# A two-layer graph kernel: more output units held back, larger adds, messages spread over more units, norm moved to VectorE

## The diff under test

- All units are now 1024 nodes in 16-row chunks cut in two, 98 in all; out is written past row N up to whole chunks.
- 62 units are kept instead of 49. 14 of them lie in a tile `places` that earlier stages use for buffers (`got`, `work`, `upto`, `vals` and others); 12 units instead of 25 stay in the ring.
- Kept and last units are added in pairs, 4 KB to a row and 512 KB to a transfer: 37 adds instead of 74.
- The 49 message batches are spread over 61 units (five units to about four batches) from unit 21 on.
- 27 batches are gathered before the scatters instead of 30; unit inputs are loaded 6 units ahead instead of 8.
- The norm of a unit moves from ScalarE (eight activations with relu) to VectorE (eight tensor_scalar); relu comes in ScalarE's copy of the transposed tile.

```diff
+UNITS = 2 * (FULL + 1)
 DIRECT = 24
-KEPT = ROUNDS
-LAST = UNITS + 1 - DIRECT - KEPT
+PLACES = 14
+KEPT = ROUNDS - 1 + PLACES
+LAST = UNITS - DIRECT - KEPT
 NX = 12
-X_AHEAD = 8
-AHEAD = 30
-EDGE_FROM = DIRECT - 3
+X_AHEAD = 6
+AHEAD = 27
+SPREAD = 61
+EDGE_AT = [DIRECT - 3 + e * SPREAD // ROUNDS for e in range(ROUNDS)]
...
+        def kept_at(t, n):
+            if t < PLACES:
+                return places[:, t * R8 * D:(t + n) * R8 * D]
+            return big[:, (t - PLACES) * R8 * D:(t - PLACES + n) * R8 * D]
...
-            out8 = out.rearrange("(n r) w -> n (r w)", r=R8)
+            out16 = out.rearrange("(n r) w -> n (r w)", r=ROWS)
...
             pool.wait_ge(scattered, 64 * (OUT + ROUNDS))
-            for f in range(LAST):
-                s = DIRECT + KEPT + f
-                pool.wait_ge(y_read, s + 1)
-                after_waits()
-                add(s, xa[s % NX].rearrange("p r d -> p (r d)"), last_out[s % NX])
-                for t in range(2 * f, min(2 * f + 2, KEPT)):
-                    add(DIRECT + t, slots[:, t, :], kept_out)
+            pool.wait_ge(y_read, DIRECT + KEPT)
+            kept = 0
+            for f in range(LAST // 2):
+                for t in range(kept, KEPT // 2 * (f + 1) // (LAST // 2)):
+                    add(DIRECT // 2 + t, kept_at(2 * t, 2), kept_out)
+                    kept = t + 1
+                s = DIRECT + KEPT + 2 * f
+                pool.wait_ge(y_read, s + 2)
+                after_waits()
+                n = s % NX
+                add(s // 2, area[:, n * HALF:(n + 2) * HALF], last_out[n // 2])
...
+            def node_norm(s):
                 dve.wait_ge(rstd_ready, OUT + s + 1)
-                V.scalar_tensor_tensor(out=shift[:], in0=mean2[:, 0:R8], scalar=0.5, in1=rstd[:, 0:R8],
-                                       op0=ALU.mult, op1=ALU.mult).then_inc(shift_ready, 1)
+                link(V.scalar_tensor_tensor(out=shift[:], in0=mean2[:, 0:R8], scalar=0.5, in1=rstd[:, 0:R8],
+                                       op0=ALU.mult, op1=ALU.mult))
+                if s >= NB:
+                    dve.wait_ge(catT_done, node_group(s - NB, 1) + 1)
+                for r in range(R8):
+                    ins = V.tensor_scalar(cat[s % NB][:, r, 1, :], xa[s % NX][:, r, :], rstd[:, r:r + 1], shift[:, r:r + 1], ALU.mult, ALU.add)
+                ins.then_inc(cat_ready, 1)
...
             for s in range(ALL):
                 if s + 2 < ALL:
                     node_statistics(s + 2)
                 if s:
                     output(s - 1)
-                e = s - EDGE_FROM
-                if 0 < e <= ROUNDS:
-                    message(e - 1)
-                if 0 <= e < ROUNDS:
-                    equal(e)
+                e = edge_behind(s - 1)
+                if e is not None:
+                    message(e)
+                e = edge_behind(s)
+                if e is not None:
+                    equal(e)
+                if s + 2 < ALL:
+                    node_norm(s + 2)
...
-                A.copy(catT[g % 2][:], CATT[:, g % 2, :]).then_inc(catT_copied, 1)
+                A.activation(catT[g % 2][:], CATT[:, g % 2, :], ACT.Relu).then_inc(catT_copied, 1)
...
-            def node_h(s):
-                act.wait_ge(shift_ready, s + 1)
-                if s >= NB:
-                    act.wait_ge(catT_done, node_group(s - NB, 1) + 1)
-                for r in range(R8):
-                    ins = A.activation(cat[s % NB][:, r, 1, :], xa[s % NX][:, r, :], ACT.Relu, bias=shift[:, r:r + 1], scale=rstd[:, r:r + 1])
-                ins.then_inc(cat_ready, 1)
```

More of the change, by code:

```diff
@@ L3 @@
 from contextlib import ExitStack
+import math
 N, E, D, HEADS, HID = 100000, 25000, 64, 4, 128
@@ L24 @@
 TAIL_WHOLE = TAIL // 16 * 16
+PAST = (FULL + 1) * CHUNK
 NB = 4
@@ L46 @@
 R8 = 8
-UNIT = P * R8
-UNITS = N // UNIT
-UTAIL = (N - UNITS * UNIT) // R8
+UNITS = 2 * (FULL + 1)
 DIRECT = 24
-KEPT = ROUNDS
-LAST = UNITS + 1 - DIRECT - KEPT
+PLACES = 14
+KEPT = ROUNDS - 1 + PLACES
+LAST = UNITS - DIRECT - KEPT
 NX = 12
-X_AHEAD = 8
-AHEAD = 30
-EDGE_FROM = DIRECT - 3
-assert UNITS * UNIT + UTAIL * R8 == N
+X_AHEAD = 6
+AHEAD = 27
+SPREAD = 61
+EDGE_AT = [DIRECT - 3 + e * SPREAD // ROUNDS for e in range(ROUNDS)]
+assert DIRECT % 2 == KEPT % 2 == LAST % 2 == NX % 2 == PLACES % 2 == 0 and LAST <= NX and len(set(EDGE_AT)) == ROUNDS
 def pieces(j):
@@ L93, in gnn_kernel, with place @@
         ident = sb("ident", [P, P])
-        upto = sb("upto", [P, TILES * P])
-        work = sb("work", [P, ZW])
-        zeros = work[:, :]
+        places = sb("places", [P, PLACES * R8 * D])
+        taken = 0
+        def place(*shape):
+            nonlocal taken
+            n = math.prod(shape)
+            taken += n
+            assert taken <= PLACES * R8 * D
+            names = "abc"[:len(shape)]
+            return places[:, taken - n:taken].rearrange(f"p ({' '.join(names)}) -> p {' '.join(names)}", **dict(zip(names, shape))) \
+                if len(shape) > 1 else places[:, taken - n:taken]
+        got = [place(TILES * 2 * D) for _n in range(NB)]
+        work = place(ZW)
+        zeros = work[:, :]
+        upto = place(TILES * P)
+        vals = [place(TILES, W) for _n in range(2)]
+        q_sb, qk, x1_e = place(TILES, D), place(TILES, D), place(TILES, D)
+        lo_f, hi_f, hi_half, part_i = place(COLS), place(COLS), place(COLS), place(COLS).bitcast(i32)
+        spare, dst_key = place(ROUNDS, TILES).bitcast(i32), place(ROUNDS, TILES).bitcast(i32)
+        x_rows = place(ROUNDS, 2 * TILES).bitcast(i32)
+        cnt, cnt_sq = place(ROUNDS, TILES), place(ROUNDS, TILES)
         mid = work[:, 0:R8 * D].rearrange("p (r d) -> p r d", d=D)
@@ L111, in gnn_kernel @@
         src_key = sb("src_key", [P, ROUNDS, TILES], i32)
-        dst_key = sb("dst_key", [P, ROUNDS, TILES], i32)
-        spare = sb("spare", [P, ROUNDS, TILES], i32)
-        x_rows = sb("x_rows", [P, ROUNDS, 2 * TILES], i32)
         keys_f = sb("keys_f", [P, 2 * ROUNDS, 2 * TILES])
         dst_row = sb("dst_row", [P, ROUNDS, TILES], i32)
[L117 to L120, removed]
         lane_i = sb("lane_i", [P, 2], i32)
         lane = sb("lane", [P, 2])
-        unit_row = sb("unit_row", [P, UNITS + 1], i32)
-        cnt = sb("cnt", [P, ROUNDS, TILES])
-        cnt_sq = sb("cnt_sq", [P, ROUNDS, TILES])
+        chunk_row = sb("chunk_row", [P, FULL + 1], i32)
         cnt_inv = sb("cnt_inv", [P, ROUNDS, TILES])
@@ L188, in gnn_kernel @@
         weight = sb("weight", [P, TILES, HEADS])
-        got = ring(sb, "got", [P, TILES * 2 * D])
         x_pair = [t[:].rearrange("p (j e d) -> p j e d", e=2, d=D) for t in got]
@@ L198, in gnn_kernel @@
         hT = catT[0]
-        q_sb = sb("q_sb", [P, TILES, D])
-        qk = sb("qk", [P, TILES, D])
         att = sb("att", [P, TILES, HEADS])
         att_c = sb("att_c", [P, TILES, HEADS])
-        vals = two(sb, "vals", [P, TILES, W])
         z_inv = sb("z_inv", [P, TILES, HEADS])
-        x1_e = sb("x1_e", [P, TILES, D])
         h_e = two(sb, "h_e", [P, TILES, D])
@@ L258, in gnn_kernel @@
         direct_out = [sem(f"direct_stored{n}") for n in range(NX)]
-        shift_ready, cat_ready, y_read, msg_ready = sem("shift_ready"), sem("cat_ready"), sem("y_read"), sem("messages_ready")
+        cat_ready, y_read, msg_ready = sem("cat_ready"), sem("y_read"), sem("messages_ready")
         catT_done, catT_copied, g_done, g_ready, w2_done = sem("catT_done"), sem("catT_copied"), sem("g_done"), sem("g_ready"), sem("w2_done")
         kept_out = sem("kept_added")
-        last_out = [sem(f"last_added{n}") for n in range(NX)]
+        last_out = [sem(f"last_added{n}") for n in range(NX // 2)]
         def chunk_of(t):
@@ L271, in unit_of @@
         def unit_of(t, u):
[L272 to L277, removed]
+            return all_chunks_of(t)[u // 2][:, u % 2 * R8 * D:(u % 2 + 1) * R8 * D]
+        def kept_at(t, n):
+            if t < PLACES:
+                return places[:, t * R8 * D:(t + n) * R8 * D]
+            return big[:, (t - PLACES) * R8 * D:(t - PLACES + n) * R8 * D]
         def bcast(col, inner):
@@ L292, in node_group, with edge_behind @@
         def node_group(s, q):
-            return 2 * s + min(max(s - EDGE_FROM, 0), ROUNDS) + q
+            return 2 * s + len([a for a in EDGE_AT if a < s]) + q
         def edge_group(e):
-            return 2 * (EDGE_FROM + e) + e + 2
-        def edges_beside(s):
-            return s - EDGE_FROM if 0 <= s - EDGE_FROM < ROUNDS else None
+            return 2 * (EDGE_AT[e] + 1) + e
+        def edge_behind(s):
+            return EDGE_AT.index(s) if s in EDGE_AT else None
         def key_row_of(b):
@@ L303, in key_row_of @@
             return flat.rearrange("(a n) -> a n", a=1).broadcast_to([P, TILES * P])
-        ALL = DIRECT + KEPT + LAST
+        ALL = UNITS
         SAGE, OUT = ROUNDS, 2 * ROUNDS
@@ L344, in load_lo_row @@
                 sp.dma_start(lo_row[r % 2], row.broadcast_to([P, w])).then_inc(lo_row_in[r % 2], 16)
```

(80 more changed lines are left out.)

## The computation

```python
h = jnp.maximum(_layernorm(x, axis=-1), 0.0)
x = x + attention(h, Wq, Wk, Wv, edge_index)      # 25000 edges, 4 heads, segment sums by src
h = jnp.maximum(_layernorm(x, axis=-1), 0.0)
# two SAGE layers; agg is the mean of a node's in-edges
def _sage_conv(x, src, dst, Wl, b, Wr, n_nodes):
    ssum = jax.ops.segment_sum(x[src], dst, num_segments=n_nodes)
    agg = jnp.where(cnt > 0, ssum / jnp.maximum(cnt, 1), 0.0)
    return agg @ Wl + b + x @ Wr
h1 = jax.nn.relu(_sage_conv(h, src, dst, W1l, b1, W1r, n))
x = x + _sage_conv(h1, src, dst, W2l, b2, W2r, n)
```

## Baseline

| | us |
|---|---|
| median of 3 runs | 2324.63 (2324.07 to 2329.21) |
| the profiled execution's own time | 2327.18 |
| its span | 2325.5 |
| GpSimd busy | 1818.4 (78%) |
| TensorE matmul busy | 1446.4 (62%) |
| VectorE busy | 1177.1 (51%) |
| ScalarE busy | 1050.7 (45%) |
| DMA, mean over the span | 139 GB/s |

### One profiled run, no edit

How to read it: one execution, slowest core, us unless ns; L and a number is a source line. 1 busy time by engine, 2 the same in 40 slices (tenths; PEclk the granted TensorE clock), 3 DMA queues, 4 the chain that set the end, 5 groups by cost and what they waited for, 6 DMA issues and landing times. The chain is left out here.

```text
span 2325.5 us, 29874 instructions
## 1 busy us (share of the span) xinstructions
PE 1446.4 (62%) x8164; PEld 1121.4 (48%) x8164; DVE 1177.1 (51%) x5384; ACT 1050.7 (45%) x2993; POOL 1818.4 (78%) x1462
## 2 busy tenths in 40 slices
PE   2466666666676663433333333279998889988783
PEld 1344444444444442333333333246776777777562
DVE  4366545665565555756555566434443333334441
ACT  2557552222222222222222222269876666667892
POOL 7788778777777777888888888777778887876787
PEclk9788877888888875555555555589999999999997
DMA  8954444544454456766666666456655555555799
GB/s 303 349 105 104 102 90 94 110 106 99 100 114 95 103 116 197 194 171 168 165 173 159 180 152 164 85 141 177 152 103 98 101 89 93 95 101 91 134 233 141
DMA packets 312841, 322.51 MB, mean 139 GB/s; under 512 B 211020, under 2 KB 215378, under 8 KB 312676
## 3 DMA queue, kind: packets, MB, share of 16 engines
q1 hardware_dynamic: 177556, 229.36, 30.6%
q0 software_dynamic: 120416, 65.25, 26.1%
q10 hardware_dynamic: 14704, 26.00, 3.4%
HBM read 175.56 MB, written 144.91 MB: 138 GB/s over the span
## 5 line engine op out<-in xcount | busy, mean ns | idle before, releaser
L987 PE MATMUL bank<-h_e,same 128*128 128x64 f32 x1960 | 344.2, 353 | 397.9 <-DVE same L633 396.1
L987 PEld LDWEIGHTS bank<-h_e,same 128*128 128x128 f32 x1960 | 332.3, 266 | 405.8 <-ACT h_e L930 403.9
L463 POOL DMA_INDIRECT got<-in_x,x_rows x352 | 341.8, 971 | 108.7 <-issue 103.4
L474 POOL DMA_INDIRECT out<-sums,dst_row x196 | 311.4, 1589 | 91.0 <-issue 89.5
L474 POOL DMA_INDIRECT agg_sums<-sums,dst_row x196 | 316.0, 1612 | 68.6 <-issue 58.6
L474 POOL DMA_INDIRECT att_sums<-sums,sum_row x196 | 309.9, 1581 | 67.9 <-issue 59.8
L1084 PE MATMUL bank<-catT,w 128*128 128x512 f32 x490 | 265.3, 624 | 57.3 <-ACT catT L949 54.6
L961 ACT ACTIVATE area<-area,shift,rstd 128x64 f32<-128x64 f32 x784 | 269.4, 430 | 0.5 <-DVE shift L792 0.5
L1097 PEld LDWEIGHTS bank<-w2r,gT 128*128 128x128 f32 x1568 | 207.8, 195 | 90.9 <-issue 68.3
L855 ACT COPY sums<-bank 128x256 f32<-128x256 f32 (+1 forms) x147 | 55.4, 377 | 424.5 <-PE bank L987 323.0
L463 POOL DMA_INDIRECT big<-agg_sums,src_key x196 | 190.3, 971 | 64.0 <-issue 58.2
(11 more groups left out here) (134 smaller groups left out, 2738.6 us busy)
## 6 DMA issues: line engine op xcount, KB each, us to landing
att_sums<-work SPq DMA_DIRECT2D x49, 552.5 KB, 20.5
area<-att_sums SPq DMA_DIRECT2D x49, 544.0 KB, 4.7
agg_sums<-work SPq DMA_DIRECT2D x49, 520.0 KB, 2.9
key_row<-key_dram ACTq DMA_DIRECT2D x98, 256.0 KB, 4.6
x_dram<-area SPq DMA_DIRECT2D x49, 512.0 KB, 2.8
area<-x_dram SPq DMA_DIRECT2D x97, 256.0 KB, 4.5
area<-agg_sums SPq DMA_DIRECT2D x97, 256.0 KB, 4.8
area<-in_x SPq DMA_DIRECT2D x48, 512.0 KB, 3.5
```

The lines of the kernel that those rows point to most:

```text
L463: pool.indirect_dma_start(out=to, out_offset=None, in_=table, in_offset=bass.IndirectOffsetOnAxis(ap=row, axis=0)).then_inc(s, 16)
L474: pool.indirect_dma_start(out=table, out_offset=bass.IndirectOffsetOnAxis(ap=row_of(j), axis=0), in_=values[:, j, :], in_offset=None, comp ...
L987: ins = T.matmul(to[:, i * width:(i + 1) * width], same[b % 2][:, pieces(j) + i * P:pieces(j) + (i + 1) * P], values[:, j, :], start=(j == ...
```

## Timing with the edit

The kernel now needs 0.89% less time.

| | before | after |
|---|---|---|
| median, same chip | 2326.03 us (2324.07 to 2329.21) | 2302.89 us (2299.97 to 2314.9) |
| ratio | | 0.9911 (95%: 0.9896 to 0.9926) |
| span of the profiled execution | 2325.5 us | 2299.7 us |

The change saves 23 us, about 0.9%. The profiled spans differ by 25.8 us, and three terms make up all of that. The timeline of GpSimd after the change shows where they lie (start us, us, engine, line, operation, idle before); it answers to the earlier trace rows.

The account below looks back on a forecast made before the run. It took GpSimd to set the order of the scatters and the transfers to bound the adds: 2324.6 - 7 (scatters ending earlier) - 27 (adds) = about 2290 us, 8 times in 10 between 2255 and 2318.

Parts of the forecast that it names:

- The adds were to be bound by the transfers instead of GpSimd: Adds after the scatters: transfers bound at about 175 GB/s, so 37 adds take 111 us, 27 less than before.
- the share of the transfer engines had stood at 1.14: Adds with unit loads before the change: share 1.14 at 235 GB/s, the ground for expecting the transfers to bound.
- The loop was to grow from 10.25 to 10.35 us a batch: Scatter loop: five units to four batches and three more batches gathered there cost 5 us in all.
- TensorE's part: Scatter loop: TensorE rises from about 8.85 to about 10 us a batch, just under GpSimd's 10.25.
- GpSimd's usual step: Scatter loop: about 10.25 us a batch, four issues and the landing of the previous batch following one another.
- Twelve fewer gathers were to start the scatters 12 us earlier: Before the first scatter: gathers at 1.25 us give 15 us, 12 counted because 24 direct units must be stored first.
- only 16 units left behind the loop would end TensorE's part near 2240 us: After the last batch: 16 units left instead of 28, so TensorE is done near 2240 us and no longer bounds.
- Slower, through adds no faster than 140 GB/s and a loop paced at 10.7 us: Output part: 4 KB adds gain no speed and the denser mix slows batches, ending near 2335 us; chance of slower 0.12.
- -12, +5 and -27: Output part, in us: scatters start 12 earlier, their loop takes 5 more, the adds take 27 less.

## Looking back

### Why the prediction was right in direction and range, and too hopeful by 13 us

The main cause: before, GpSimd set the end. It issued 74 adds of 256 KB, one every 1.86 us, which is 138 us. An issue of 512 KB takes it just as long, so with 37 adds it no longer holds the transfers back. The 19.4 MB of adds went out in 110.0 us instead of 141.5, and the stretch from the first add to the end of the span shrinks from 145.2 to 114.9 us. With the adds cut back to 256 KB and all else as changed, that stretch took 146.1 us, and the kernel 1.0027 of the time before.

The larger adds paid only together with the spreading of the message batches. With one batch to a unit again and the large adds kept, the kernel took 1.0038 of the time before, with both 0.9908 to 0.9911. Fewer units, and so fewer of their loads, are left behind the first add when the batches are spread: 21.8 MB passed there in all, against 27.2 MB before and 27.5 MB with one batch to a unit again. The run with one batch to a unit also changed the order of the adds, and the larger adds were never put alone into the kernel before, so the two shares are not taken apart.

- **The adds were to be bound by the transfers instead of GpSimd, at about 175 GB/s in 111 us, 27 us less.** Right, in mechanism and in size: the 19.4 MB took 110.0 us from the first issue to the last byte, 176 GB/s. In the flat part all transfers together ran at 210 GB/s; the rest is the unit loads, the start, and some 3 us in which the transfers ran dry after GpSimd's wait of 30.66 us. That the share of the transfer engines had stood at 1.14 was weak ground, since a share of about 1 appears at 142 GB/s and at 210 alike; the queueing is seen in the landing times, 24.6 us after the issue.
- **The loop was to grow from 10.25 to 10.35 us a batch, 5 us in all, since TensorE at about 10 us stays under GpSimd's 10.25.** This is the term that failed: the loop grew by 15.3 us, to 10.6 us a batch. TensorE's part was right. It was busy 490.5 us for 49 batches, 10.0 us each (from 9.2 before, not 8.85), and a batch's sums were ready at least 13.5 us before its first scatter, so it held up nothing. GpSimd's usual step held too: the times between the first scatters of batches have a median of 10.2 us before and 10.3 after. What the sum had left out is that the landing of a batch, for which the next one waits, does not stay at 3 us.

  Steps over 11 us number 4 before and 12 after, and their excess over 10.2 us is 6.9 us before and 20.4 after. With one batch to a unit a unit's loads come at nearly the same point of most batches. With five units to four batches they drift, and in 15 of 48 batches a unit's input load was issued within 2 us of the last scatter (8 before, 6 with one batch to a unit again). Those 15 landings have a median of 4.5 us, the other 33 of 3.0, and all 12 long steps follow one of the 15. With one batch to a unit again the loop fell back to 506.9 us, 12.2 less, with as many gathers in it; its landings add up to 159.3 us, 12.0 less than the 171.3 with the spreading. (Two more traces with the spreading have loops of 522.3 and 523.8 us.) So the spreading is shown as the cause of most of the growth. That the loads do it is read from the times in the traces; no run moved the loads alone.
- **Twelve fewer gathers were to start the scatters 12 us earlier.** They did so, by 10.8 us, but as far as the runs show the end doesn't depend on it. With 30 batches ahead again the kernel took 0.9893 of the time before, beside 0.9908 with 27, a difference within the intervals. The scatters started 9.5 us later there, the loop was 8.9 us shorter, and two more units were finished at the first add.
- **That only 16 units left behind the loop would end TensorE's part near 2240 us.** Wrong, though without much harm: the adds starve the loads of the last units. A load of aggregated sums, 4.7 us as the median over the kernel, took 26.2 us as the median behind the first add; the last unit's output came at 2277.5.
- **Slower, through adds no faster than 140 GB/s and a loop paced at 10.7 us by TensorE, VectorE with the norms and their waits.** The adds were faster. The loop came close, at 10.6 us a batch, but not through TensorE or through the norm. With the norm put back on ScalarE the kernel took 0.9951 and the loop was longer still (528.6 us), so the move is worth roughly 10 us of the 23. Why the loop was longer there stays open.

The terms -10.8, +15.3 and -30.3 add up to -25.8 us, the difference of the two profiled spans, where I had -12, +5 and -27. The loop's error of 10 us, less the 3 us that the adds gained beyond the forecast, is the larger part of the 13 us by which the median of 2302.89 missed 2290. That the range held was not luck: no two large errors cancel.

### What to carry to other kernels

Where an engine issues transfers back to back at a fixed interval, the bytes in one issue set the rate, up to what the transfer engines carry. Raise them, and look at once at what else needs the transfers in that stretch: work left there pays. Work moved into an earlier stage pays off only as far as it leaves alone what that stage waits for in every step. Here the engines had room for it, but its loads fell on the landings that the chain of scatters waits for. An earlier start is worth nothing where a later stage makes it up.

### What the runs showed of the hardware that was not expected

- An indirect add of 128 rows costs GpSimd 1.55 to 1.57 us whether a row has 2 KB or 4 KB, as it does for the scatters with 256 B to a row (1.59 us on average). At 2 KB adds alone moved 140 to 142 GB/s, paced by GpSimd; at 4 KB adds with few loads moved 210 GB/s, paced by the transfers. The share of the transfer engines was 1.04 to 1.07 in all of these, so it did not tell the two apart.
- A scatter of 128 rows of 256 B lands later when a load of 256 KB is issued close to it: 4.5 us after its issue as the median where the load came within 2 us, 3.0 us otherwise, and up to 5.8 us. The scatters here wait for each other's landing and paid for it, while the mean share of the transfer engines, 0.56 in the loop, gave no sign of it.
- While adds of 4 KB rows queue, small loads starve. A load of aggregated sums is 256 KB in pieces of 256 B, 64 to an engine if they are spread evenly over 16. It landed after 26.2 us as the median in this stretch, and after 7.4 us with adds of 2 KB that did not queue. 26.2 us over 64 pieces is 0.41 us a piece. At 210 GB/s over 16 engines a 4 KB row takes 0.31 us, so by this estimate each piece waited for about one row of an add. The Trainium skill's page "DMA: Bandwidth & Descriptors", section "SWDGE vs HWDGE vs iDMA", says that an engine takes turns between the queues that GpSimd's descriptors and the hardware's feed. The landing times here agree with that, but no run shows the turns themselves. Even the issue of one such load took 19.34 us, as the timeline of SyncE's queue shows:

```profile
2219.04 19.34 SPq L412 DMA_DIRECT2D area<-agg_sums  x1
```
